# A three-layer hybrid block on eight cores: attention work dealt out anew between four engines, with a new order of all steps

### Which function is being tuned?

```
x = in_x                                       # 16 sequences, 512 tokens, D = 128, float32
x = x + mamba(layernorm(x))                    # "m": conv, 16 states, a scan over tokens for 256 channels
x = x + ffn(layernorm(x))                      # "a"
x = x + linear_attention(layernorm(x))         # "l"
x = x + ffn(layernorm(x))                      # "c": the same function and weights as "a"

def ffn(x):                                    # H = 16 heads of HD = 8
    h = rmsnorm(x)                             # with gamma1
    q = (h @ Wq + bq).reshape(b, t, 16, 8)
    k, v = split(((h @ Wdown + bdown) @ Wup + bup).reshape(b, t, 16, 16))
    att = softmax(einsum('bthd,btgd->bthg', q, k) / sqrt(8))   # 16 x 16 scores inside each token
    out = einsum('bthg,btgd->bthd', att, v)
    x = x + (out @ Wo + bo)
    h2 = rmsnorm(x)                            # with gamma2
    gate = softmax(h2 @ Wg + bg)               # 8 experts, all of them used
    return x + einsum('btd,edf,bte->btf', h2, We, gate)

def mamba state loop, for each state k of 16:  # h[t] = exp(dt*A_k)*h[t-1] + dt*x*B_k ; y += h*C_k
```

### What was edited?

The arithmetic is the same; the lists are new. Both products and both sums of the attention passes, the gate products and the expert sums go to other engines in part (the tiles or experts of each list, before and after):

| step, engine | a0 | a1 | c0 | c1 |
|---|---|---|---|---|
| qk, GpSimd | 1 3 -> 0 2 | 2 -> 2 | 3 -> 1 | 1 2 -> none |
| qk, VectorE | 0 2 -> 1 3 | 0 1 3 -> 0 1 3 | 0 1 2 -> 0 2 3 | 0 3 -> 0 1 2 3 |
| pv, GpSimd | 0 1 2 3 -> 1 2 | 0 1 2 3 -> 0 1 | 0 1 3 -> 2 3 | 0 1 2 3 -> 0 1 |
| pv, VectorE | none -> 0 3 | none -> 2 3 | 2 -> 0 1 | none -> 2 3 |
| score, VectorE (others TensorE) | 0 1 2 3 -> 1 3 | 0 2 3 -> 0 1 3 | 2 3 -> 0 3 | 0 3 -> 0 2 3 |
| sum, VectorE (others TensorE) | 0 -> 3 | 0 1 -> 3 | none -> none | 0 -> 3 |
| gated, VectorE (others ScalarE) | 6 -> 6 | 0 1 5 -> 1 2 3 4 | 6 -> 1 5 7 | 1 3 4 7 -> 0 1 2 3 4 5 7 |
| share, GpSimd (others TensorE) | 1 2 3 7 -> 3 4 5 7 | 1 3 5 7 -> 1 2 3 4 5 | 0 1 2 4 5 7 -> 0 1 2 4 7 | 0 1 2 3 5 7 -> 0 1 2 3 4 5 7 |

All four lists are in a new order, the Mamba steps too: sequence 0's first steps stand ahead of more of sequence 1's, and pass a of sequence 0 stands earlier among the scans of sequence 1. Step `o`, which divides by the softmax's total, can now take tiles in any mixture from VectorE's and TensorE's sums. The diff, with the lists of GpSimd and VectorE whole and those of ScalarE and TensorE cut:

```diff
--- before.py
+++ after.py
@@ -38,67 +38,67 @@
 
 POOL_PLAN = """
 m0.rstd m0.pick m1.rstd m0.w:0 m0.w:1 m0.w:2 m0.w:3 m0.w:4 m0.w:5 m0.w:6 m0.w:7 m0.w:8 m0.w:9 m0.w:10 m0.w:11 m0.w:12
-m0.w:13 m0.w:14 m0.w:15 m1.w:0 m1.w:1 m1.w:2 m1.w:3 m1.w:4 m1.w:5 a0.rstd m1.w:6 m1.w:7 m1.w:8 m1.w:9 m1.w:10 m1.w:11
-a0.qk:1 m1.w:12 m1.w:13 a0.qk:3 m1.w:14 m1.w:15 a0.pv:0 a0.pv:1 a0.pv:2 a0.pv:3 a1.rstd a0.rstd2 a1.pv:0 a1.qk:2
-a1.pv:1 a0.xx1 a0.share:1 a0.share:2 a0.share:3 a1.pv:2 a1.pv:3 a0.share:7 l0.xb l0.rstd a1.xx1 a1.rstd2 a1.share:1
-a1.share:3 a1.share:5 a1.share:7 l1.xb l1.rstd l0.out_rstd c0.rstd c0.qk:3 c0.pv:0 l1.out_rstd c1.rstd c0.pv:1 c0.pv:3
-c1.qk:1 c1.pv:0 c1.qk:2 c1.pv:1 c1.pv:2 c1.pv:3 c0.rstd2 c0.xx1 c0.share:0 c0.share:1 c1.xx1 c1.rstd2 c0.share:2
-c0.share:4 c0.share:5 c1.share:0 c1.share:1 c1.share:2 c1.share:3 c0.share:7 c1.share:5 c1.share:7
+m0.w:13 m0.w:14 m0.w:15 m1.w:0 m1.w:1 m1.w:2 a0.rstd m1.w:3 m1.w:4 m1.w:5 m1.w:6 m1.w:7 a0.qk:0 m1.w:8 m1.w:9 m1.w:10
+a0.qk:2 m1.w:11 a0.pv:1 m1.w:12 m1.w:13 a0.pv:2 m1.w:14 m1.w:15 a1.rstd a0.rstd2 a0.xx1 a1.qk:2 a1.pv:0 a1.pv:1
+a0.share:3 a0.share:4 a0.share:5 a0.share:7 a1.xx1 a1.rstd2 l0.xb l0.rstd a1.share:1 a1.share:2 a1.share:3 a1.share:4
+a1.share:5 l1.xb l1.rstd l0.out_rstd c0.rstd c0.qk:1 l1.out_rstd c1.rstd c0.pv:2 c0.pv:3 c1.pv:0 c1.pv:1 c0.xx1
+c0.rstd2 c1.rstd2 c0.share:0 c0.share:1 c1.xx1 c0.share:2 c1.share:0 c1.share:1 c1.share:2 c1.share:3 c1.share:4
+c0.share:4 c1.share:5 c0.share:7 c1.share:7
 """
 VECTOR_PLAN = """
-m0.norm m0.shifts m0.taps m0.rows:0 m0.rows_low:0 m1.norm m1.shifts m0.xc:0 m0.weights m0.xc:1 m0.rows:1 m0.bc
-m0.rows_low:1 m0.z:0 m0.bc_low m0.s:0 m0.z:1 m1.xc:0 m1.xc:1 m1.z:0 m0.s:1 m1.z:1 m1.bc m0.dt:0 m0.u:0 m1.s:0 m0.dt:1
-m0.u:1 m0.bx:0 m0.scan:0 m1.dt:0 m0.bx:1 m0.scan:1 m0.bx:2 m0.scan:2 m1.s:1 m0.bx:3 m0.scan:3 m0.bx:4 m1.dt:1
-m0.scan:4 m0.bx:5 m0.scan:5 m0.bx:6 m0.scan:6 m0.bx:7 m0.scan:7 m0.bx:8 m0.scan:8 m1.bc_low m0.bx:9 m0.scan:9 m1.u:0
-m0.bx:10 m0.scan:10 m0.bx:11 m0.scan:11 m0.bx:12 m0.scan:12 m0.bx:13 m0.scan:13 m0.bx:14 m0.scan:14 m1.u:1 m0.bx:15
-m0.scan:15 m1.bx:0 m1.scan:0 m1.bx:1 m1.scan:1 m1.bx:2 m1.scan:2 m1.bx:3 m1.scan:3 m1.bx:4 m0.gate m1.scan:4 m1.bx:5
-m1.scan:5 m1.bx:6 m1.scan:6 a0.norm m1.bx:7 m1.scan:7 m1.bx:8 m1.scan:8 a0.shifts m1.bx:9 m1.scan:9 m1.bx:10
-m1.scan:10 m1.bx:11 m1.scan:11 m1.bx:12 m1.scan:12 m1.bx:13 m1.scan:13 a0.qk:0 a0.qk:2 a0.score:0 m1.bx:14 a0.shift:0
-m1.scan:14 m1.bx:15 m1.scan:15 a0.score:1 a0.shift:1 a0.score:2 m1.gate a0.shift:2 a0.score:3 a0.shift:3 a0.sum:0
-a0.total a1.norm a1.shifts a0.o a0.norm2 a0.logits a1.qk:0 a1.qk:1 a1.score:0 a1.shift:0 a0.gate a1.sum:0 a1.shift:1
-a1.sum:1 a1.score:2 a1.shift:2 a1.qk:3 a1.score:3 a1.shift:3 a0.gated:6 a1.total a0.y:0 a0.y:1 l0.norm l0.shifts a1.o
-a1.norm2 a1.logits a1.gate a1.gated:0 a1.gated:1 l0.k l0.q l0.k_rstd a1.gated:5 l0.v a1.y:0 a1.y:1 l0.kv l1.norm
-l1.shifts l0.out l0.xl c0.norm l1.k c0.shifts l1.k_rstd l1.q l1.v c0.qk:0 c0.qk:1 c0.shift:0 l1.kv c0.score:3 l1.out
-l1.xl c1.norm c0.shift:1 c1.shifts c0.qk:2 c0.score:2 c0.shift:2 c0.shift:3 c0.pv:2 c1.qk:0 c1.score:0 c1.shift:0
-c0.total c0.o c1.sum:0 c1.shift:1 c1.qk:3 c1.score:3 c1.shift:2 c1.shift:3 c1.total c0.norm2 c0.logits c0.gate c1.o
-c1.norm2 c1.logits c1.gate c1.gated:1 c1.gated:3 c0.gated:6 c1.gated:4 c1.gated:7 c0.y:0 c0.y:1 c1.y:0 c1.y:1
+m0.norm m0.shifts m0.taps m0.rows:0 m0.rows_low:0 m1.norm m1.shifts m0.xc:0 m0.xc:1 m0.weights m0.z:0 m0.z:1 m0.bc
+m0.bc_low m0.rows:1 m1.xc:0 m0.s:0 m0.s:1 m0.dt:0 m0.dt:1 m1.xc:1 m1.z:0 m0.u:0 m0.u:1 m0.bx:0 m1.z:1 m0.scan:0
+m0.bx:1 m1.bc m0.scan:1 m1.s:0 m0.bx:2 m0.scan:2 m1.s:1 m0.bx:3 m1.dt:0 m1.dt:1 m0.scan:3 m0.bx:4 m0.scan:4 m0.bx:5
+m0.scan:5 m1.u:0 m0.bx:6 m0.scan:6 m0.bx:7 m0.scan:7 m0.bx:8 m0.scan:8 m1.u:1 m0.bx:9 m0.scan:9 m0.bx:10 m0.scan:10
+m0.bx:11 m0.scan:11 m0.bx:12 m0.scan:12 m0.bx:13 m0.scan:13 m0.bx:14 m0.scan:14 m1.bc_low m0.bx:15 m0.scan:15 m1.bx:0
+m1.scan:0 m1.bx:1 m1.scan:1 m0.gate m1.bx:2 m1.scan:2 m0.rows_low:1 m1.bx:3 a0.norm m1.scan:3 a0.shifts m1.bx:4
+m1.scan:4 m1.bx:5 m1.scan:5 m1.bx:6 m1.scan:6 m1.bx:7 m1.scan:7 m1.bx:8 m1.scan:8 m1.bx:9 m1.scan:9 m1.bx:10 a0.qk:1
+a0.shift:0 m1.scan:10 a0.pv:0 m1.bx:11 a0.score:1 m1.scan:11 a0.shift:1 a0.qk:3 m1.bx:12 m1.scan:12 a0.shift:2
+m1.bx:13 m1.scan:13 m1.bx:14 m1.scan:14 a0.score:3 m1.bx:15 a0.shift:3 m1.scan:15 a0.pv:3 a0.sum:3 m1.gate a0.total
+a0.o a1.norm a1.shifts a0.norm2 a0.logits a0.gate a1.qk:0 a1.qk:1 a1.score:0 a1.shift:0 a1.qk:3 a1.score:1 a1.shift:1
+a1.score:3 a1.shift:2 a1.shift:3 a1.total a1.pv:2 a1.pv:3 a1.sum:3 a1.o a0.gated:6 a1.norm2 a0.y:0 a1.logits a1.gate
+a0.y:1 l0.norm l0.shifts a1.gated:1 a1.gated:2 a1.gated:3 a1.gated:4 l0.k l0.q l0.k_rstd l0.v a1.y:0 a1.y:1 l0.kv
+l1.norm l1.shifts l0.out l0.xl c0.norm l1.k c0.shifts l1.k_rstd l1.q l1.v c0.qk:0 l1.kv c0.score:0 c0.shift:0 l1.out
+c0.qk:2 l1.xl c0.pv:0 c1.norm c0.shift:1 c0.shift:2 c1.shifts c0.qk:3 c0.pv:1 c0.score:3 c0.shift:3 c1.qk:0 c1.qk:1
+c1.qk:2 c1.qk:3 c1.score:0 c1.shift:0 c1.score:2 c1.shift:1 c1.shift:2 c1.score:3 c0.total c1.shift:3 c0.o c1.pv:2
+c1.pv:3 c1.sum:3 c1.total c1.o c0.norm2 c0.logits c1.norm2 c0.gate c1.logits c0.gated:1 c1.gate c1.gated:0 c1.gated:1
+c1.gated:2 c1.gated:3 c0.gated:5 c1.gated:4 c1.gated:5 c0.gated:7 c1.gated:7 c0.y:0 c0.y:1 c1.y:0 c1.y:1
 """
 SCALAR_PLAN = """
-m0.nrm m0.nT m0.rows_hi:0 m0.rows_mid:0 m0.conv:0 m0.rows_hi:1 m0.conv:1 m1.nrm m1.nT m0.z:0 m0.dt_low m0.bc
-m0.rows_mid:1 m0.bc_mid m0.z:1 m1.conv:0 m0.abs:0 m0.exp:0 m0.abs:1 m0.exp:1 m1.conv:1 m1.z:0 m0.s2:0 m1.z:1 m1.dt_low
-m1.bc m1.abs:0 m1.exp:0 m0.s2:1 m0.rates m0.decay:0 m1.s2:0 m0.decay:1 m1.abs:1 m1.exp:1 m0.cc:0 m0.decay:2 m0.cc:1
...
+m0.nrm m0.nT m0.rows_hi:0 m0.rows_mid:0 m0.conv:0 m0.conv:1 m1.nrm m0.rows_hi:1 m1.nT m0.z:0 m0.z:1 m0.bc m0.dt_low
+m0.rates m0.bc_mid m1.conv:0 m0.abs:0 m0.exp:0 m0.abs:1 m0.exp:1 m0.s2:0 m0.s2:1 m1.z:0 m1.conv:1 m0.cc:0 m0.cc:1
+m0.decay:0 m0.decay:1 m1.z:1 m1.bc m1.dt_low m1.abs:0 m1.exp:0 m1.abs:1 m0.decay:2 m0.decay:3 m1.exp:1 m1.s2:0 m1.s2:1
+m0.decay:4 m0.cc:2 m1.bc_mid m0.cc:3 m0.decay:5 m0.cc:4 m0.cc:5 m0.cc:6 m0.decay:6 m0.decay:7 m0.cc:7 m0.decay:8
...
 """
 TENSOR_PLAN = """
-m0.turn m0.conv:0 m0.conv:1 m0.z:0 m0.z:1 m1.turn m0.xp m1.conv:0 m0.dt:0 m0.dt:1 m1.conv:1 m1.z:0 m0.c:0 m1.z:1 m1.xp
-m1.dt:0 m1.dt:1 m0.b:0 m0.b:1 m0.b:2 m0.c:1 m0.skip m0.b:3 m0.c:2 m0.y:0 m0.b:4 m0.y:1 m0.c:3 m0.c:4 m0.y:2 m0.c:5
...
-m1.y:2 m1.b:5 m0.out m1.c:5 m1.b:6 m1.c:6 m1.y:3 m1.y:4 m1.b:7 m1.y:5 m1.b:8 m1.c:7 m1.c:8 m1.y:6 m1.b:9 m1.c:9 m1.y:7
-m1.b:10 a0.turn m1.y:8 m1.c:10 m1.b:11 a0.lat a0.q m1.c:11 m1.b:12 m1.y:9 a0.v a0.k m1.b:13 m1.b:14 m1.y:10 m1.y:11
-m1.c:12 m1.c:13 m1.b:15 m1.c:14 m1.y:12 m1.c:15 m1.y:13 m1.y:14 m1.y:15 m1.out a0.sum:1 a0.sum:2 a0.sum:3 a1.turn a0.o
-a0.base1 a0.proj a0.x1turn a1.lat a1.q a0.logits a1.k a1.v a0.expert:0 a1.score:1 a0.expert:1 a0.share:0 a0.expert:2
...
+m0.turn m0.conv:0 m0.conv:1 m0.z:0 m0.z:1 m1.turn m0.xp m1.conv:0 m0.dt:0 m0.dt:1 m0.c:0 m1.z:0 m1.conv:1 m0.b:0
+m0.c:1 m0.c:2 m1.z:1 m1.xp m0.b:1 m1.dt:0 m1.dt:1 m0.b:2 m0.b:3 m0.skip m0.y:0 m0.y:1 m0.b:4 m0.c:3 m0.c:4 m0.y:2
...
+m1.c:4 m1.y:1 m1.y:2 a0.turn m1.c:5 m1.b:5 m1.y:3 a0.lat m1.c:6 m1.b:6 m1.y:4 a0.q m1.c:7 m1.b:7 m1.y:5 m1.c:8 m1.b:8
+a0.v a0.k m1.y:6 m1.c:9 m1.b:9 m1.y:7 m1.b:10 a0.score:0 m1.c:10 m1.c:11 m1.b:11 m1.y:8 m1.y:9 a0.sum:0 m1.y:10
+m1.b:12 m1.c:12 a0.score:2 m1.b:13 m1.c:13 m1.y:11 m1.b:14 a0.sum:1 m1.b:15 m1.c:14 m1.y:12 m1.c:15 m1.y:13 a0.sum:2
+m1.y:14 m1.y:15 m1.out a0.o a0.base1 a0.proj a0.x1turn a0.logits a1.turn a0.expert:0 a1.lat a1.q a1.k a0.expert:1 a1.v
...
 """
 
 
@@ -831,15 +831,17 @@
                         s.rec[:, :], s.prob.rearrange("p c (h g) -> p (c h) g", g=H), AX.X, ALU.add))
                 if step == "o":
                     link(dve, s.steps, dve.reciprocal(s.rec[:, :], s.rec[:, :]))
-                    dve.wait_ge(*made(VECTOR_SUM, b, p, TILES - 1, "", "pv_summed"))
-
-                    own = sum(("ac"[p] + str(b), n) in VECTOR_SUM for n in range(TILES))
-                    for first, end, summed in ((0, own, s.o), (own, TILES, by_tile(high))):
-                        if end > first:
-                            ins = dve.tensor_tensor(
-                                s.o[:, first:end, :].rearrange("p c (h e) -> p (c h) e", e=HD),
-                                summed[:, first:end, :].rearrange("p c (h e) -> p (c h) e", e=HD),
-                                s.rec[:, first * H:end * H, None].broadcast_to([P, (end - first) * H, HD]), ALU.mult)
+                    own = [by_vector(VECTOR_SUM, b, p, n) for n in range(TILES)]
+                    if not all(own):
+                        dve.wait_ge(s["pv_summed"].sem, sum(("ac"[r] + str(b), n) not in VECTOR_SUM
+                                                            for r in range(p + 1) for n in range(TILES)))
+                    edges = [n for n in range(TILES) if n == 0 or own[n] != own[n - 1]] + [TILES]
```

(36 more changed lines are left out.)

19 lines of the change are left out of this document (11 added, 8 removed).

### Where does the old version spend its time?

The page is one execution under the profiler, slowest core; times in us unless marked ns, Lnnn a source line. Parts: engine busy times, 40 slices in busy tenths (PEclk is TensorE's granted clock), DMA queues, the critical chain, the costliest instruction groups (busy, mean ns, idle before and its releaser), DMA issues. The chain is left out here.

```text
span 402.6 us, 4035 instructions; the slowest of 8 cores (394.4 to 402.6 us)
## 1 busy us (share of the span) xinstructions
PE 313.2 (78%) x1388; PEld 198.0 (49%) x1388; DVE 296.6 (74%) x405; ACT 174.4 (43%) x391; POOL 225.6 (56%) x102
## 2 busy tenths in 40 slices
PE   4899628688879789746688663989957787998995
...
DVE  5634699999999999999991785734575987884443
ACT  3476786544425438731006223226546006012572
POOL 1400024656474657678991089733341657999575
...
GB/s 185 160 1 0 1 0 2 0 0 0 0 0 0 2 2 1 0 0 0 2 0 2 0 0 0 2 1 2 1 0 2 0 1 2 0 2 0 2 2 52
DMA packets 3284, 4.25 MB, mean 11 GB/s; under 512 B 406, under 2 KB 2591, under 8 KB 3136
## 3 DMA queue, kind: packets, MB, share of 16 engines
...
## 5 line engine op out<-in xcount | busy, mean ns | idle before, releaser
L527 POOL TENSOR_TENSOR weighed<-hs,c_sb 128x1024 f32<-128x1024 f32 x32 | 77.4, 2421 | 87.1 <-ACT c_sb L985 55.2
L1089 PE MATMUL bank<-q_arena,early 128*128 128x128 f32 (+2 forms) x508 | 91.9, 339 | 13.3 <-DVE q_arena L453 5.7
L1089 PEld LDWEIGHTS bank<-q_arena,early 128*128 128x128 f32 x508 | 70.8, 203 | 22.8 <-DVE q_arena L453 6.1
L1089 PE MATMUL bank<-weighed,early 128*128 128x512 f32 x128 | 76.1, 734 | 2.9 <-POOL weighed L527 2.8
L708 DVE TENSOR_TENSOR_SCAN hs<-d_a,bank 128x1024 f32<-128x1024 f32 x32 | 73.1, 2285 | 2.5 <-POOL weighed L527 0.9
L1089 PE MATMUL bank<-late,q_arena 128*128 128x128 f32 (+1 forms) x388 | 54.6, 294 | 9.8 <-ACT q_arena L1077 7.2
L1089 PEld LDWEIGHTS bank<-late,q_arena 128*128 128x128 f32 x388 | 52.3, 209 | 17.5 <-ACT q_arena L1077 7.6
L1089 PE MATMUL bank<-q_bc_parts,pickb 96*128 96x512 bf16 x64 | 26.8, 471 | 35.5 <-DVE bank L699 24.5
L466 POOL TENSOR_TENSOR q_arena<-q_arena 128x2048 f32<-128x2048 f32 x11 | 47.6, 4342 | 9.1 <-ACT q_arena L1047 9.0
L977 ACT ACTIVATE d_a<-q_arena,middle 128x511 f32<-128x511 f32 x64 | 41.5, 710 | 14.3 <-DVE hs L708 12.5
L1089 PEld LDWEIGHTS bank<-weighed,early 128*128 128x128 f32 x128 | 28.8, 232 | 35.0 <-issue 25.2
...
## 6 DMA issues: line engine op xcount, KB each, us to landing
...
```

The lines of the kernel that those rows point to most:

```text
L527: pool.tensor_tensor(weighed[:, k % 2, :, :], hs[:, k % 2, :, :], c_sb[:, k % 2, None, :].broadcast_to([P, HALVES, TOK]), ALU.mult) \
L1089: return pe.matmul(out, lhsT, rhs, start=start, stop=stop)
```

### How long did it take before?

| | value |
|---|---|
| median of three runs | 402.26 us |
| profiled execution's own time | 404.61 us |
| its span (slowest core; all cores) | 402.6 us (394.4 to 402.6) |
| granted TensorE clock, over the cores | 0.846 to 0.909 |
| TensorE matmul busy | 313.2 us (78%) |
| VectorE busy | 296.6 us (74%) |
| GpSimd busy | 225.6 us (56%) |
| ScalarE busy | 174.4 us (43%) |

### What was expected?

VectorE was taken to bound the kernel until 190.8 us, then a chain through GpSimd's products and VectorE. 402.3 - 6 - 11 - 4 = 381 us; 382 us was predicted as likeliest, range 370 to 398 us.

### Faster or slower?

Run time went down by 4.6%.

The kernel after takes 385.07 us, the median of four runs (383.45 to 387.00); four runs of the kernel before had a median of 403.31 us. The ratio is 0.954, with a 95% interval of 0.945 to 0.963: about 18 us faster.

The account below looks back on a forecast made before the run.

Parts of the forecast that it names:

- the start: Before the scans: sequence 0 goes first, first product about 8 us sooner, some 2 us returning between scans; net -6 us.
- pass a: First attention pass: products leave GpSimd for VectorE, TensorE's sums move under the scans; -8 us sequence 0, -3 us sequence 1.
- pass c: Last attention pass: two of GpSimd's three late products leave, up to -9 us; -4 us booked for fuller VectorE and TensorE.
- reasons given: Sequence 0's attention: GpSimd's last three products, 12.11 us, leave the path; TensorE has room for sums under the scans.
- The way to the other side: Moved work delays VectorE and TensorE between scans, TensorE bounds the last attention pass: 412 us; slower by over 2%, chance 0.06.

### Why was the prediction right: the total was met, and one of its three terms was not?

**The time.** 382 us was forecast with a range of 370 to 398, and 385.1 us was measured. The forecast had three terms: -6 us for the start, -11 us for pass a, -4 us for pass c. The marks, which are the moments at which chosen steps begin or end in the one profiled execution of each kernel, as medians of its eight cores, show -7.4, -10.7 and +0.9 us.

**The main cause** is pass a: its new order and its new dealing together put sequence 0's attention under sequence 1's scans and take GpSimd's products, with TensorE's sums over the heads behind them, off its path. From the end of the scans to that sequence's attention output it was 25.8 us and is 10.3 us, while the scans themselves, with more of pass a among them, took 75.5 us instead of 70.2 (from sequence 1's first product). Measured from that first product to sequence 0's attention output (between the medians of the cores), the kernel before takes 96.0 us. With the old order and nine products moved to VectorE it is 94.4 us, with the new lists and those nine products back on GpSimd 96.3, and with both together 85.8. So neither half, as built here, makes this gain by itself. As whole kernels the two halves were even slower than before, 406.5 us (0.9 to 3.2% more) and 414.6 us (2.5 to 4.2% more), but by the marks that loss arises mostly in pass c, which took 97.6 and 102.2 us instead of 91.6. That no other list could make one half pay is not shown.

**The start: right.** The forecast was that VectorE would begin the scans 8 us sooner by finishing sequence 0's preparation ahead of sequence 1's, with 2 us of it coming back between the scans: -6 us. The first product came 7.4 us sooner (6.3 us among the cores at a like clock), and sequence 1's first product still 7.2 us (108.7 instead of 115.9), so next to nothing came back between the scans of sequence 0. With the start's order alone changed, the head start was 7.4 us at the end of the scans and 5.5 us at the end of the span; the kernel took 397.0 us against 399.4, a gain of 1.6 to 4.8 us by its interval. The term's mechanism holds; its size in the timed runs is rather 3 than 6 us.

**Pass a: right in sum, and by luck in its parts.** -8 us was booked for sequence 0 and -3 us for sequence 1. The gain between the first product and the start of pass c is 10.7 us (18.1 less 7.4). Sequence 0's attention output gains 10.0 us of that by itself, sequence 1's another 5.6 us, and 4.9 us are given back before pass c; no run shows by what. Of the reasons given, two were tried. Giving just two products of sequence 0 back to GpSimd, with TensorE's sum moved so that it doesn't hold up the scans, took 393.3 us, 0.983 of the kernel before instead of 0.954, and set sequence 0's output back by 4.6 us, counted from sequence 1's first product. Giving two score sums back to VectorE made the scans end 4.9 us later, as two reductions of 2.28 us should, with 388.2 us in all; its interval (0.951 to 0.989) is too wide to call that time different from the kernel after. One price was misread: 4.34 us, called GpSimd's undisturbed time for a product, is a mean with waits in it. Undisturbed, the product took 4.06 us in the layout for TensorE's head sum and 4.49 us in the one for VectorE's reduction.

**Pass c: the step that failed.** The step was that GpSimd's last three products, 14.0 us, held the end because TensorE could only then sum the last of them; two of them would leave, and -4 us would remain. They did leave: GpSimd ends its last two products at 342.1 us on the slowest core, and sequence 1's attention output is 2.6 us nearer to the start of the pass (63.1 us instead of 65.7). But the end isn't nearer: 92.5 us instead of 91.6. With the old pass c in the new kernel, 383.4 us were measured, the same ratio to before (0.956) as with the new one (0.954).

The trace of before already shows that the wait was hardly there. TensorE before, then VectorE and TensorE after, each on the slowest core:

```profile
355.88 0.60 PE L1093 MATMUL bank<-early,q_arena 128*128 128x128 f32 x4
...
363.78 3.84 PE L1089 MATMUL bank<-q_arena,early 128*128 128x128 f32 x32 [1.44 <-POOL q_arena L466]
...
368.27 7.40 PE L1089 MATMUL bank<-q_arena,early 128*128 128x128 f32 x64
...
342.30 0.69 DVE L841 TENSOR_TENSOR q_arena<-bank,q_rec 128x512 f32<-128x512 f32 x1
...
338.17 12.61 PE L1091 MATMUL bank<-q_arena,early 128*128 128x128 f32 x96 [4.82 <-POOL q_arena L466]
350.62 0.60 PE L1095 MATMUL bank<-early,q_arena 128*128 128x128 f32 x4
```

Before, TensorE waited for GpSimd once in the last 60 us, 1.44 us for the first of the three products. From 363.78 us on it had work without a stop, and it reached the last sum at about 372 us, when GpSimd's last product (371.8 us) had just ended. So two engines were level there, and relieving one of them of its last two products could not give the 9 us that the step started from.

After, three things stand in the rows. VectorE, with five more products, is busy without a gap from 306 to 352 us. Sequence 0's output comes 53.7 us into the pass instead of 42.2. TensorE takes it up only at 350.62 us, 61.3 us into the pass on this core instead of 44.7 (355.88 us before), though its last head sum was done by 333.4 us: VectorE's list has sequence 1's four score products ahead of the division, and TensorE's list has three head sums of sequence 1 ahead of its next step, the first of which waited 4.82 us for GpSimd. Then both sequences' sixteen experts fell together, and the tail from sequence 1's output to the end grew from 25.9 to 29.4 us, with ten of GpSimd's additions in a row (13.13 us). Only the old and the new pass c as wholes were compared by a run; which of these three costs what is read from the rows and was not tried. The forecast did name VectorE's new work and TensorE's fullness as reasons to book little.

**The way to the other side.** It was described as VectorE and TensorE being held up between the scans, with 412 us. The hold-up exists, and it appeared as soon as the lists and the dealing didn't fit each other: with the nine products back on GpSimd in the new lists TensorE stood for 8.87 us at one sum and the scans stopped for 6.31 us. That the kernel then took 414.6 us, near the 412, is chance: most of its loss arose in pass c.
